# A recommendation tower: nine one-hot tables in the first block and seven in the last

## The edit

Block 0 looks up nine tables and gathers 17 fields, the last block looks up seven and gathers 19. `h1` becomes a fourth staging place in the ring of table loads, and all nine tables are loaded and split ahead of block 0's gram products. In block 0 a turn of four transposes comes behind every two lookups instead of behind every one, and VectorE makes both halves of a unit of one-hot matrices ahead of a copy and two splits.

```diff
-ONEHOTS = (7, 9, 9, 9, 9, 9, 9, 9)
+ONEHOTS = (9, 9, 9, 9, 9, 9, 9, 7)
...
-    STAGES = 3
+    STAGES = 4
...
+    FIRST_TURNS = {min(2 * g + 1, NO - 1): g for g in range(TG[0])}
...
             if f < NO:
-                place = gram[:, f * CHUNKS * D:(f + 1) * CHUNKS * D] if f < STAGES else None
-                if STAGES <= f < ONEHOTS[0]:
-                    g = f % STAGES
-                    place = gram[:, g * CHUNKS * D:(g + 1) * CHUNKS * D]
-                elif f >= ONEHOTS[0]:
-                    place = h1_flat
+                g = f % STAGES
+                place = gram[:, g * CHUNKS * D:(g + 1) * CHUNKS * D] if g < STAGES - 1 else h1_flat
...
             load_unit(0)
+            load_unit(1)
             eng.dma_start(gather_ids[:, TB:, :], ids[:, TB:, :]).then_inc(other_ids_loaded, 16)
-            load_unit(1)
-            load_dense(0)
             load_unit(2)
             load_ids(0, 1)
-            load_unit(ONEHOTS[0])
-            for f in range(STAGES, ONEHOTS[0]):
+            load_unit(3)
+            load_dense(0)
+            for f in range(STAGES, NO):
                 eng.wait_ge(lo_made, f - STAGES + 1)
                 load_unit(f)
...
                 if n == 0:
-                    for f in range(ONEHOTS[0] + 1, NO):
-                        eng.wait_ge(lo_made, f)
-                        load_unit(f)
                     eng.wait_ge(lo_made, NO)
...
             for n in range(NB):
-                early = EARLY if n else 0
-                for k in range(max(TG[n] - early, ONEHOTS[n])):
-                    if EARLY_ONEHOTS[n] <= k < ONEHOTS[n]:
-                        onehots(n, k)
-                    if k + early < TG[n]:
-                        transposes(n, 0, k + early)
+                if n == 0:
+                    for f in range(NO):
+                        onehots(0, f)
+                        if f in FIRST_TURNS:
+                            transposes(0, 0, FIRST_TURNS[f])
+                else:
+                    for k in range(max(TG[n] - EARLY, ONEHOTS[n])):
+                        if EARLY_ONEHOTS[n] <= k < ONEHOTS[n]:
+                            onehots(n, k)
+                        if k + EARLY < TG[n]:
+                            transposes(n, 0, k + EARLY)
...
-                    eng.wait_ge(lo_made, ONEHOTS[0])
+                    eng.wait_ge(lo_made, NO)
...
                 if n == 0:
-                    for k in range(max(TG[n], ONEHOTS[n])):
-                        if k < ONEHOTS[n]:
-                            if k % UNIT == 0:
-                                onehot_half(0, k)
-                                onehot_half(0, k + 1)
-                            split_low(k)
-                        if 0 < k <= TG[n]:
-                            fields_out(n, 0, k - 1)
-                    dense_field(n)
-                    split_low(ONEHOTS[0])
+                    onehot_half(0, 0)
+                    split_low(0)
+                    onehot_half(0, 1)
+                    split_low(1)
+                    for u in range(1, UNITS[0]):
+                        onehot_half(0, 2 * u)
+                        onehot_half(0, 2 * u + 1)
+                        fields_out(0, 0, u - 1)
+                        for f in range(UNIT * u, min(UNIT * (u + 1), NO)):
+                            split_low(f)
+                    for g in range(UNITS[0] - 1, TG[0]):
+                        fields_out(0, 0, g)
+                    dense_field(0)
```

More of the change, by code:

```diff
@@ L49, in dlrm_tower @@
     assert D == P and max(K1) <= P and K1[0] == K1[1] and len(ONEHOTS) == NB and max(ONEHOTS) == NO
-    assert max(GATHERS) == NG_MAX
+    assert max(GATHERS) == NG_MAX and ONEHOTS[0] == NO
     QUADS = 4
@@ L77, in dlrm_tower @@
     EARLY_ONEHOTS = [0, 2] + [1] * (NB - 2)
+    FIRST_TURNS = {min(2 * g + 1, NO - 1): g for g in range(TG[0])}
+    assert len(FIRST_TURNS) == TG[0]
     USES = []
@@ L174, in dlrm_tower @@
                                          .rearrange("p (i b) -> p i b", b=P)
-        assert STAGES * CHUNKS * D <= NI * P and C1 * BS == CHUNKS * D == 2 * U1 and C2 * BS == U1
+        assert (STAGES - 1) * CHUNKS * D <= NI * P and C1 * BS == CHUNKS * D == 2 * U1 and C2 * BS == U1
         assert TB * NG_MAX * D >= NI * P
@@ L547, in _ @@
             for n in range(NB):
[L548 to L551, removed]
-                    if k < ONEHOTS[n]:
[L553 to L557, removed]
+                if n == 0:
+                    for f in range(NO):
+                        if f + 2 < NO:
+                            split_high(f + 2)
+                        onehots_out(0, f)
+                        if f in FIRST_TURNS:
+                            fields_out(0, 0, FIRST_TURNS[f])
+                else:
+                    for k in range(max(TG[n] - EARLY, ONEHOTS[n])):
+                        if k < ONEHOTS[n]:
+                            onehots_out(n, k)
+                        if k + EARLY < TG[n]:
+                            fields_out(n, 0, k + EARLY)
+                        if k == ONEHOTS[n] - 4:
+                            pairs_high(n - 1)
                 if n == 1:
@@ L562, in _ @@
                         layer1_out(n - 1, c)
-                if n == 0:
-                    split_high(ONEHOTS[0])
                 fields_out(n, 1, 0)
@@ L570, in _ @@
                         fields_out(n, 1, 1 + m)
-                    if n == 0 and ONEHOTS[0] + 1 + m < NO:
-                        split_high(ONEHOTS[0] + 1 + m)
                 if n == 0:
@@ L675, in _ @@
             for n in range(NB):
-                early = EARLY if n else 0
                 if n == 0:
-                    for k in range(max(TG[n], ONEHOTS[n])):
-                        if k < ONEHOTS[n]:
-                            if k % UNIT == 0:
-                                onehot_half(0, k)
-                                onehot_half(0, k + 1)
-                            split_low(k)
-                        if 0 < k <= TG[n]:
-                            fields_out(n, 0, k - 1)
-                    dense_field(n)
-                    split_low(ONEHOTS[0])
+                    onehot_half(0, 0)
[11 more added lines that the diff above has]
+                    dense_field(0)
                 else:
                     dense_field(n)
-                    for k in range(max(TG[n] - early, ONEHOTS[n])):
+                    for k in range(max(TG[n] - EARLY, ONEHOTS[n])):
                         if k + ahead < 2 * UNITS[n]:
                             onehot_half(n, k + ahead)
-                        if k + early < TG[n]:
-                            fields_out(n, 0, k + early)
+                        if k + EARLY < TG[n]:
+                            fields_out(n, 0, k + EARLY)
                     pairs_low(n - 1)
@@ L706, in _ @@
                         fields_out(n, 1, 1 + m)
-                    if n == 0 and ONEHOTS[0] + 1 + m < NO:
-                        split_low(ONEHOTS[0] + 1 + m)
                     if not last_block(n) and ahead < 2 * RING:
```

## What the kernel has to compute

```python
e = jnp.stack([tbl_0[ids[:, 0]], ..., tbl_25[ids[:, 25]]], axis=1)
T = jnp.concatenate([dense[:, None, :], e], axis=1)      # 2048 x 27 x 128
Z = jnp.einsum('bnd,bmd->bnm', T, T)
z = Z[:, iu0, iu1]                                       # pairs above the diagonal
h = jnp.concatenate([z, r_dense], axis=1)
h = jnp.maximum(h @ W_top1 + b_top1, 0.0)                # 479 -> 512
h = jnp.maximum(h @ W_top2 + b_top2, 0.0)                # 512 -> 256
y = h @ W_top3
```

## Where the time went without the edit

| | before |
|---|---|
| median of 3 runs | 413.27 us (412.56 to 415.26) |
| profiled execution, its span | 413.91 us, 412.2 us |
| PE busy | 369.6 us, 90% |
| POOL (GpSimd) busy | 296.4 us, 72% |
| DVE, ACT busy | 51%, 43% |
| `rows` gathers, POOL | x276, mean 1046 ns |
| idle ahead of the gathers, by issue | 83.2 us |
| granted TensorE clock, 50 to 60 us, 60 to 70 us | 0.67, 0.65 |
| granted TensorE clock, 70 to 395 us | 1.00 |
| PE busy, 50 to 60 us, 120 to 180 us | 5.66 of 10, 59.05 of 60 us |

### Profiler output for the unedited kernel

One profiled execution on the slowest core, in us unless ns is written; L12 is line 12 of the kernel. 1 busy time (PEld: TensorE's weight loads), 2 busy tenths in 40 slices (PEclk: granted clock), 3 DMA queues, 4 the chain that ended last, 5 costly groups with the idle time before them and its releaser, 6 DMA issues.

```text
span 412.2 us, 7810 instructions
## 1 busy us (share of the span) xinstructions
PE 369.6 (90%) x2948; PEld 352.8 (86%) x2948; DVE 208.8 (51%) x490; ACT 178.5 (43%) x390; POOL 296.4 (72%) x291
## 2 busy tenths in 40 slices
PE   0849568899999999999999999999999999999966
PEld 0838458799989998999989998999889998999945
DVE  5756922573518662593429461785248361832210
ACT  3432431633544452644454353544364354445512
POOL 6777877777777777777777777777777777773420
PEclk9979957999999999999999999999999999999989
DMA  7963413242223413251223313251224323221110
GB/s 243 328 220 117 146 49 106 54 151 79 54 76 85 147 51 82 61 173 46 68 73 115 117 46 86 69 166 45 71 71 125 101 57 80 64 53 33 20 21 0
DMA packets 22848, 38.64 MB, mean 94 GB/s; under 512 B 7269, under 2 KB 14655, under 8 KB 22813
## 3 DMA queue, kind: packets, MB, share of 16 engines
q0 software_dynamic: 9536, 18.29, 16.6%
q1 hardware_dynamic: 13276, 19.86, 15.2%
HBM read 35.02 MB, written 0.01 MB: 85 GB/s over the span
## 4 chain that ended last, share of the span: by engine, by line
POOL 64%; issue 19%; PE 11%; DMA 3%; SPq 1%; ACT 1%; DVE 0%; ACTq 0%; POOLq 0%
POOL rows L320 63%; PE layer L355 4%; PE gram_ps L370 2%; DMA rows<-in_table,gather_ids 1%; PE layer L387 1%; PE layer L389 1%; SPq L226 1%; PE layer L388 1%; DMA pairs<-gram 1%; PE layer L423 1%; PE turned L342 1%; POOL pairs L226 1%; DMA pairs<-rows 1%; DMA gather_ids<-in_ids 0%; ACT gram L518 0%
## 5 line engine op out<-in xcount | busy, mean ns | idle before, releaser
L320 POOL DMA_INDIRECT rows<-in_table,gather_ids x276 | 288.6, 1046 | 85.3 <-issue 83.2
L355 PE MATMUL layer<-onehot,table_hi 128*128 128x256 f32 x560 | 139.1, 289 | 11.5 <-DVE table_lo L667 10.8
L355 PE MATMUL layer<-onehot,table_lo 128*128 128x256 f32 x560 | 136.0, 283 | 0.0
L609 DVE TENSOR_SCALAR onehot<-ids_all,row_number 128x512 fp32r<-128x512 int32 (+1 forms) x312 | 125.6, 464 | 17.7 <-PE layer L355 8.8
L370 PE MATMUL gram_ps<-fieldsT 128*122 128x104 f32 x1024 | 123.0, 276 | 5.3 <-ACT gram L518 3.9
L370 PEld LDWEIGHTS gram_ps<-fieldsT 128*122 128x122 f32 x1024 | 118.6, 193 | 10.0 <-ACT gram L518 5.1
L355 PEld LDWEIGHTS layer<-onehot,table_hi 128*128 128x128 f32 x560 | 107.5, 192 | 11.6 <-issue 10.8
L355 PEld LDWEIGHTS layer<-onehot,table_lo 128*128 128x128 f32 x560 | 107.5, 192 | 0.0
L518 ACT ACTIVATE gram<-gram_ps 26x208 f32<-26x208 f32 x180 | 60.7, 337 | 63.6 <-PE gram_ps L370 37.3
L490 ACT ACTIVATE fieldsT<-layer 128x256 f32<-128x256 f32 x70 | 44.7, 638 | 74.7 <-PE layer L355 74.4
L342 PE MATMUL turned<-ident,rows 128*128 128x128 f32 x276 | 48.8, 284 | 18.6 <-DMA rows<-in_table,gather_ids 17.7
(11 more groups left out here) (40 smaller groups left out, 173.4 us busy)
## 6 DMA issues: line engine op xcount, KB each, us to landing
ids_all<-in_ids_t SPq DMA_DIRECT2D x8, 640.0 KB
rows<-in_table,gather_ids POOLq DMA_INDIRECT x276, 2.6
ids_all<-in_ids_t SPq DMA_DIRECT2D x8, 512.0 KB
gram<-in_tables SPq DMA_DIRECT2D x7, 512.0 KB, 6.4
denseT<-in_dense SPq DMA_DIRECT2D x8, 128.0 KB, 2.4
h<-in_tables SPq DMA_DIRECT2D x2, 512.0 KB, 7.0
h<-in_w SPq DMA_DIRECT2D x4, 256.0 KB, 3.1
pairs<-gram SPq DMA_DIRECT2D x15, 39.0 KB
```

Of the source, the lines that this page charges most:

```text
L320: eng.indirect_dma_start(rows[:, h, f, :], None, gather_tables[f], bass.IndirectOffsetOnAxis(ap=gather_ids[:, n * TB + h, f:f + 1], axis=0))\
L355: mm = eng.matmul(bank(use)[:, 0:BS], part[:, f, half * HC + c, :], onehot[:, u % RING, f % UNIT, half * HC + c, :], start=(half == 0 and ...
L609: eng.tensor_scalar(onehot[:, u % RING, 0:last + 1 - first, c, :], ids_all[:, first:last + 1, :], row_number[:, c:c + 1], None, ALU.is_equal)
```

## Expected

GpSimd's indirect gathers were taken as the limit, with TensorE late only in the last block. A 4.1 us gain less some 0.2 us gave 413.3 - 3.9 = 409.4 us; predicted 409.5 us, range 406.5 to 412.8.

## Timing with the edit

Run time went down by 1.1%.

| | before | after |
|---|---|---|
| median | 414.15 us (7 runs, 412.56 to 415.26) | 409.54 us (7 runs, 407.81 to 411.55) |
| ratio, 95% interval | | 0.9891 (0.9859 to 0.9922) |
| profiled execution, its span | 413.91 us, 412.2 us | 407.81 us, 406.1 us |
| PE busy | 369.6 us | 368.8 us |
| POOL busy | 296.4 us | 294.0 us |

The change takes 1.1% off, 4.5 us by the ratio.

What follows compares the result with a forecast made beforehand.

Steps and rivals of the forecast that it cites:

- GpSimd sets the pace, and block 1 starts 5.0 us earlier.: Block 0: GpSimd's gathers are the limit; four fewer let block 1 start 5.0 us earlier, moving blocks 1 to 6 forward.
- TensorE starved in block 0, so two more lookups there should fit.: Block 0: TensorE waited for gathered rows, so two more lookups and tables should fit; blocks 1 to 6 move 5.0 us.
- TensorE reaches the last block earlier and has two lookups less to do there, so it stops being late.: Last block: TensorE arrives 5.0 us earlier with two lookups (3.8 us) less, so it no longer falls behind.
- The last gather's landing sets the last turn of transposes: 4.1 us less.: Last block, half 1: last gather lands at 377.0 us, where its transpose can start instead of 381.1 us, 4.1 us less.
- The clock falls while TensorE idles in the last block: four gram tiles take 6.8 us more, 416 us.: Last block, strongest opposing case: idling for gathers lowers TensorE's clock; four 1.7 us gram tiles take twice that, giving 416 us.

## Review

### Why the prediction was right in the sum and wrong about the last block

The main cause: in block 0 GpSimd, which issues a gather every 1.25 us at best and sets the pace up to the last block, has four gathers fewer to issue, while TensorE takes the two lookups in their place in time that it spent idle. In the quicker profile of the changed kernel the chain of work that ended last runs through the gathers and their issue up to 347.71 us (66% and 20% of the span; 53% and 16% in the second profile). With four gathers put back on GpSimd alone, whose rows nobody reads, and everything else as changed, the kernel took 414.7 us beside 413.49 us of the kernel before, and the gain was gone; the changed kernel took 409.54 us beside 414.15 us.

- **"GpSimd sets the pace, and block 1 starts 5.0 us earlier."** Right. Block 1's first gather came at 51.87 and 53.31 us in two profiles of the changed kernel, against 57.62 us before and 57.02 us in another kernel with the same block 0: 52.6 against 57.3 us on average, 4.7 us. The last block's first gather moved from 331.72 us to 324.87 and 327.63 us, so the lead lasts through six blocks.
- **"TensorE starved in block 0, so two more lookups there should fit."** Right as far as the runs show. From 0 to 65 us TensorE waited 13.7 us for gathered rows before and 4.0 us after, and 26.6 and 21.6 us with all its other waits. It was busy 5.66 of the 10 us from 50 to 60 us before and 8.09 of them after (at a granted clock of 0.50 instead of 0.67), and what stands behind moved forward all the same. With the four gathers put back the kernel was 0.2 to 0.6% slower than before; no run tells whether that is a price of the two lookups.
- **"TensorE reaches the last block earlier and has two lookups less to do there, so it stops being late."** This is the step that did not hold: TensorE did come earlier, but the two lookups fewer buy nothing. With nine lookups kept in the last block the kernel took 408.01 us (ratio 0.9866, 0.9805 to 0.9927), no slower than with seven (0.9891, 0.9859 to 0.9922). With seven in the last block and nothing else changed it took 414.07 us (ratio 1.0003, 0.9981 to 1.0026). Saved are 3.77 us, two of six lookups that take 11.30 us. Given back are 2.2 us of waits for the 18th and 19th gathered field of half 0, 0.76 us for their two transposes, and 1.45 us because the four lookups that remain behind it take 8.98 us instead of 7.53 us (four of those six at full clock). That is 4.4 us. It is 0.6 us more than is saved, and no later end is seen because TensorE had its last turn of half 0 at 348.38 us in this profile, 1.0 us ahead of the kernel with nine (349.35 us).
- **"The last gather's landing sets the last turn of transposes: 4.1 us less."** The size came out by another route, and that 409.5 us lies so near the measured 409.54 us is luck: the runs of the changed kernel alone go from 407.81 to 411.55 us. The forecast looked at the last gather of half 1 and left its issue at 374.4 us; it came at 371.90 and 375.14 us. In the changed kernel that turn followed the fourth gram tile directly, with no wait for rows, 2.9 us after the gather's issue. The wait had moved to the last gather of half 0, transposed at 351.2 us, some 24 us before that. TensorE's order of work came forward as a whole with GpSimd's lead, and with nine lookups kept in the last block it came forward as far: the gram products of half 1 started at 375.92 us there and at 375.87 us here (378.97 us in the second profile), against 381.92 us before. The gather's landing 2.6 us after its issue was well sized as a median (2.6 us in every profile), but the one that the last block waited for took 3.45 us. The Trainium skill, "DMA: Bandwidth & Descriptors", section "Anatomy of one DMA — SWDGE (gpsimd) path", puts a fixed part of about 2.0 us on a DMA issued from GpSimd. By the formula that the Trainium skill gives there, 64 KB come to an estimate of 2.15 us. The trace's 2.6 us is what decides here.
- **"The clock falls while TensorE idles in the last block: four gram tiles take 6.8 us more, 416 us."** The mechanism came true, in another place and smaller: it cost the 1.45 us above, in the lookups, and the gram tiles ran at 1.69 us each as before.
- **Not forecast:** the new order of loads and transposes in block 0 may have a small share of its own. With the counts of before and the new order alone the kernel took 413.23 us, ratio 0.9964 (0.9934 to 0.9994). The kernel with four gathers put back has the new order too and shows nothing of it (1.0039, 1.002 to 1.0059). The cause of this share, and whether it adds to the rest, stays open.

The windows of the changed kernel's trace show the return of the last block's saving. The columns are the stretch, its length, busy time and count on PE, PEld, DVE, ACT and POOL, then the granted TensorE clock, the DMA share and GB/s.

```profile
348.00:351.30 3.30, 1.07 (x8) 0.66 (x7) 1.58 (x4) 0.60 (x1) 2.69 (x3) 1.00 0.34 94
351.30:354.80 3.50, 3.50 (x17) 3.50 (x18) 1.14 (x4) 0.50 (x1) 2.59 (x4) 0.51 0.23 55
354.80:366.00 11.20, 11.20 (x97) 11.20 (x96) 2.17 (x6) 4.70 (x9) 8.46 (x10) 1.00 0.20 51
```

TensorE is busy 1.07 of 3.3 us while it waits for the two rows, then does 17 matmuls in 3.5 us at about half the clock, and then 97 in 11.2 us at the full one.

### What to carry to other kernels

Where two engines run level and one of them leads, the work to move is that which the pacemaker does at a time when the other one idles; moving the same work between them where both are busy (the last block here) trades one wait for another. A gain that the sum of a forecast explains by two steps should be tested one step at a time: here the one in block 0 carried all of it. When a block gets more gathers, look for the new wait at the last gather of each part of it, not only at the last of the run.

### What the runs showed of the hardware

- TensorE's clock went to half after two short waits. Its timeline in the changed kernel has 1.20 and 1.02 us of waiting with one transpose between them, and then matmuls at 0.21 us each for 3.5 us (granted 0.51, its lower level of 1.2 GHz). Before, the same stretch ran without such waits, at 0.12 us each.

```profile
349.86 0.33 PE L339 MATMUL turned<-ident,rows 128*128 128x128 f32 x1 [1.20 <-DMA rows<-in_table,gather_ids]
351.21 0.43 PE L339 MATMUL turned<-ident,rows 128*128 128x128 f32 x1 [1.02 <-DMA rows<-in_table,gather_ids]
```

The Trainium skill, "TensorE: Matmul & The Clock Gate", section "HAM oscillation — how this bites in real kernels", describes matmuls that wait for data and then start at half clock. The trace agrees in the half clock; its two waits are each shorter than the one that the Trainium skill describes there, and the measurement decides. Every profile with 19 gathers a half in the last block has the slower lookups (four in 8.86 to 9.07 us), and none with 17 has them (six in 11.30 or 11.31 us).
- A gather holds GpSimd for no fixed time: most take 0.94 us, with 0.30 us of issue ahead, and single ones in the kernel before up to 2.37 us for the same 64 KB (at 49.95 us). The long ones run beside VectorE's one-hot operations. These are the gather and VectorE's row, first before and then after:

```profile
49.95 2.37 POOL L320 DMA_INDIRECT rows<-in_table,gather_ids  x1 [0.31 <-issue]
49.85 1.64 DVE L609 TENSOR_SCALAR onehot<-ids_all,row_number 128x512 fp32r<-128x512 int32 x4
...
42.78 2.31 POOL L317 DMA_INDIRECT rows<-in_table,gather_ids  x1 [0.30 <-issue]
42.62 1.65 DVE L612 TENSOR_SCALAR onehot<-ids_all,row_number 128x512 fp32r<-128x512 int32 x4
```

From 40 us on the changed kernel has seven gathers longer than 1.35 us, and each overlaps with one-hot operations for 1.49 to 1.65 us. Other gathers beside such operations took 0.94 us, so this is a coincidence in time, and no run isolates the cause.
